# The low parts of the layer-1 output weights: from VectorE to GpSimd at the change of layer

## The chip, the cores and the metric

The kernel runs on one core of one Trainium2 chip. The core has TensorE (matmuls; PE in the profile), VectorE (DVE), ScalarE (ACT), GpSimd (POOL), SyncE (SP), which issues transfers here, and 16 DMA engines. The metric is the device time of one execution in microseconds; lower is better.

## The reference

Two layers of attention are applied to x of 32 items x 128 positions x 512 features, each with a residual: x = x + layer0(x), then x = x + layer1(x). A layer normalises x, forms 16 heads of queries and one shared head of keys and values, adds a null key and a bias, masks causally, takes the softmax, and ends with the output product and a normalisation:

```python
xn = layernorm(x, g_in)
q = (xn @ Wq).reshape(b, n, H, DH).transpose(0, 2, 1, 3) * scale
kv = xn @ Wkv
...
attn = jax.nn.softmax(sim, axis=-1)
out = jnp.einsum('bhij,bjd->bhid', attn, v)
out = out.transpose(0, 2, 1, 3).reshape(b, n, INNER)
out = out @ Wo
return layernorm(out, g_out)
```

Layer 1 also brings q and k of each head to unit length (`l2norm`), and its bias comes from a small network over relative positions. The output weights Wo are 1024 x 512 in each layer. Everything is float32.

## The kernel before

Work goes in steps, one item in each. In step n the engines work on several items at once: item n (scores, softmax, first half of the attention), item n+1 (projections, transposes of q and k), item n-1 (rest of the attention, output product, statistics of y), and items n+2, n+3 and n-2 (normalising x, loading, finishing y). Items 0 to 31 of layer 0 are followed by items 0 to 31 of layer 1 without a break; the steps around the change of layer are written out straight, the others are a hardware loop. There are no planner and no priorities: each engine has its own list of stages in `step`, and runs it strictly in that order. `on(d, stage, ...)` calls a stage for item n+d. Stages wait on semaphores of other engines.

Every float32 product is made of three matmuls on a high and a low part: high x high, high x low, low x high. The weights' parts are made once for each layer. For the output weights ScalarE copies `wo_raw` to the rounded high part `wo_h` (8 pieces of 128 x 512, line 602), and another engine forms the low part, `wo_l = wo_raw - wo_h`, in 8 subtractions. TensorE uses both in `output` (line 1218), in the order of pieces 0 to 7, which it enters with two waits on `wo_ready`: one before piece 0 and one before piece 4.

In layer 0 GpSimd forms `wo_l` ahead of the first step (line 485). In layer 1 VectorE does it (line 775) in `next_output`, in the step in which item 31 of layer 0 passes its output product (item n-1) and item 0 of layer 1 is item n: the first half after `split_pt` of group 1, the second half at the end of the step. ScalarE has its own `next_output` with the copies, at about the same places of its list.

The names that come up below:
- GpSimd: `masked_bias` (`bias_g`, lines 501 and 503) adds the key mask to the bias that VectorE then adds to the scores; `normalise` (`p_sb`, 511 and 513) multiplies the exponentials by the inverse sum `rden`; `norms` clamps (`ssc`, 524) and takes the power -1/2 (`rnorm`, 527) for q and k in layer 1; `inverse_deviations` (`rstd`, 535).
- VectorE: `scores` (`s_sb`), `split_qt` (`qt_l`), `split_xt` (`xt_l`, 857), `split_v` (`v_l`), `q_scale_out` (`q_nat`, 877), which scales the projections by `rnorm` and frees their bank, `y_finish` (`y_out`, 990).
- ScalarE: `split_qt` (`qt_h`), `split_xt` (`xt_h`), the exponentials (`p_raw`).
- TensorE: `project` in three parts (`bank_q`). The third uses the bank of the first, and so waits until `q_nat` of the first part has been made. `transpose_p` waits for `p_sb`.

GpSimd's list of a step, before the change:

```python
on(0, masked_bias, 3)
on(0, normalise, 0)
on(1, norms, 0)
on(1, norms, 1)
on(0, normalise, 1)
on(1, norms, 2)
on(0, normalise, 2)
on(0, normalise, 3)
on(1, masked_bias, 1)
on(1, masked_bias, 0)
inverse_deviations(at)
on(1, masked_bias, 2)
```

Of the kernel before, what the change touches and what calls it, by code (L numbers as in the profile page):

```python
# [5 lines left out]
ALU = mybir.AluOpType  # L6
ACT = mybir.ActivationFunctionType
AX = mybir.AxisListType
F32 = mybir.dt.float32
# [5 lines left out]
B = 32  # L15
# [7 lines left out]
OC = INNER // P  # L23
# [67 lines left out]
def is_item(m, layer, b):  # L91

    return isinstance(m[1], int) and m == (layer, b)
# [7 lines left out]
def stream(e, step, between=None):  # L101


    def straight(first, last):
        for n in range(first, last):
            if between:
                between(n)
            step(lambda d, n=n: ((n + d) // B, (n + d) % B) if 0 <= n + d < N else None)

    straight(-3, FIRST)  # L110
    for layer in range(LAYERS):
        with e.Fori(FIRST, LAST + 1) as i:
            step(lambda d: (layer, i + d))
        straight(layer * B + LAST + 1, (layer + 1) * B + FIRST if layer + 1 < LAYERS else N + 2)


def build(nc, x, bias0, cond, mask0, mask1, g_in, null_bias, wq, wkv, wo, g_out, q_scale, k_scale,
# [8 lines left out]
    with ExitStack() as ctx:  # L126
        def sb(name, shape, dt=F32):
            return ctx.enter_context(nc.sbuf_tensor(name, shape, dt))
# [4 lines left out]
        def sem(name):  # L133
            return ctx.enter_context(nc.semaphore(name))
# [7 lines left out]
        wo_h = sb("wo_h", [P, OC, D], F32R)  # L142
        wo_l = sb("wo_l", [P, OC, D], F32R)
        wq_raw = sb("wq_raw", [P, KC, QKV])
        wo_raw = sb("wo_raw", [P, OC, D])
# [99 lines left out]
        wo_h_ready = sem("wo_h_ready")  # L245
        wo_ready = sem("wo_ready")
# [162 lines left out]
        def _(e):  # L409
# [9 lines left out]
            def net_deviation(ve):  # L419
                e.wait_ge(net_step, ve)  # L420
                e.tensor_tensor(rstd[:, 0:1], var_eps[:, 0:1], minus_half[:, 0:1], ALU.pow).then_inc(net_step, 1)
# [9 lines left out]
            def causal_masks():  # L431
                e.memset(causal[:, :], 0.0)
                e.memset(causal_low[:, :], 0.0)
                e.memset(causal_up[:, :], 0.0).then_inc(causal_ready, 1)
                e.wait_ge(causal_ready, 1)
                e.affine_select(out=causal[:, :], in_=causal[:, :], compare_op=ALU.is_ge, fill=-BIG, base=0,
                                pattern=[[-1, P]], channel_multiplier=1)
                e.affine_select(out=causal_low[:, :], in_=causal_low[:, :], compare_op=ALU.is_ge, fill=-BIG,
                                base=HALF, pattern=[[-1, P]], channel_multiplier=1)
                e.affine_select(out=causal_up[:, :], in_=causal_up[:, :], compare_op=ALU.is_ge, fill=-BIG,  # L440
                                base=-HALF, pattern=[[-1, HALF]], channel_multiplier=1).then_inc(causal_ready, 1)
                e.wait_ge(causal_ready, 2)
                e.tensor_copy(causal_low[HALF:P, :], causal[HALF:P, :]).then_inc(causal_ready, 1)
                e.wait_ge(causal_ready, 3)
                e.tensor_copy(causal_up[0:HALF, :], causal[0:HALF, 0:HALF]).then_inc(causal_ready, 1)
                e.wait_ge(causal_ready, 4)

            def place_nulls():

                e.memset(mask_row[:, 0:2], 0.0)  # L450
                e.wait_ge(small_loaded, 16 * SMALL_LOADS)
                placed = 0
                for layer in range(LAYERS):
                    for blocks in blocks_of(layer, slice(0, P)):
                        last = e.memset(blocks[:, :, :, 1], -BIG)
                last.then_inc(nulls_placed, 1)
                for layer in range(LAYERS):
                    for pair in range(2):
                        rows = slice(pair * HALF, (pair + 1) * HALF)
                        of_pair = null_bias_sb[rows, layer, :].rearrange("p (g r e) -> p r g e", g=G, r=2)  # L460
                        for blocks in blocks_of(layer, rows):
                            placed += 1
                            e.wait_ge(nulls_placed, placed)
                            e.tensor_copy(blocks[:, :, :, 0], of_pair[:, pair, :, :]).then_inc(nulls_placed, 1)
                e.wait_ge(nulls_placed, placed + 1)

            def mask_bias0():
# [7 lines left out]
                                               seen[:, :].unsqueeze(1).broadcast_to([P, 2, keys]), ALU.add)  # L475
                last.then_inc(causal_ready, 1)

            def between(n):
                if n == -2:
                    causal_masks()  # L480
                    place_nulls()
                if n == -1:
                    for c in range(OC):
                        e.wait_ge(wo_h_ready, c + 1)
                        last = e.tensor_tensor(wo_l[:, c, :], wo_raw[:, c, :], wo_h[:, c, :].bitcast(F32), ALU.subtract)  # L485
                    last.then_inc(wo_ready, 2)
                    net_deviation(VE2)
                    mask_bias0()

# [47 lines left out]
            def step(at):  # L537
                def on(d, stage, *which):
                    if at(d) is not None:
                        stage(at(d), *which)  # L540
# [6 lines that stand above are left out]
                on(1, norms, 2)  # L547
                on(0, normalise, 2)
                on(0, normalise, 3)
                on(1, masked_bias, 1)  # L550
                on(1, masked_bias, 0)
                inverse_deviations(at)
                on(1, masked_bias, 2)
            stream(e, step, between)


# [177 lines left out]
        def _(e):  # L734
# [23 lines left out]
            def project_weights(layer, p):  # L758
# [9 lines left out]
                                                  in1=wq_h[:, c, lo:hi].bitcast(F32),  # L768
                                                  op0=ALU.mult, op1=ALU.subtract)
                last.then_inc(wq_ready[p], 1)  # L770

            def output_weights(layer, half):
                for c in range(4 * half, 4 * half + 4):
                    e.wait_ge(wo_h_ready, OC * layer + c + 1)
                    last = e.tensor_tensor(wo_l[:, c, :], wo_raw[:, c, :], wo_h[:, c, :].bitcast(F32), ALU.subtract)
                last.then_inc(wo_ready, 1)

            def net_norm(pre, st, mv, ve, rstd_step, cen, gain, g):

# [213 lines left out]
            def step(at):  # L993
                def on(d, stage, *which):
                    if at(d) is not None:
                        stage(at(d), *which)

                on(1, split_xt)
                on(1, start_weights)
                on(0, scores, 0)  # L1000
                on(0, maxima, 0)
                on(0, scores, 1)
                on(-2, y_center)
                on(0, maxima, 1)
                on(0, sums, 0)
                on(1, q_sums, 0)
                on(0, scores, 2)
                on(0, split_v)
                on(0, maxima, 2)
                on(1, q_scale_out, 0)  # L1010
                on(1, next_weights, 0)
                on(1, q_sums, 1)
                on(-2, y_finish)
                on(0, scores, 3)
                on(2, ln_apply)
                on(2, start_first_part)
                on(1, start_net)
                on(0, sums, 1)
                on(1, take_mask)
                on(1, q_scale_out, 1)  # L1020
                on(1, next_weights, 1)
                on(1, q_sums, 2)
                on(0, sums, 2)
                on(0, maxima, 3)
                on(0, split_pt, 0)
                on(-1, split_ot, 1)
                on(0, start_table)
                on(1, q_scale_out, 2)
                on(1, next_weights, 2)
                on(1, split_qt, 0)  # L1030
                on(1, start_silu, [0])
                on(0, split_pt, 1)
                on(-1, next_output, 0)
                on(3, x_stats)
                on(0, sums, 3)
                on(1, split_qt, 1)
                on(1, start_silu, [1])
                on(0, split_pt, 2)
                on(-1, y_stats)
                on(1, split_kt)  # L1040
                on(1, start_silu, [2, 3])
                means_variances(at)
                on(0, split_ot, 0)
                on(0, split_pt, 3)
                on(-1, next_output, 1)

            def start_first_part(m):
                if is_item(m, 0, 0):
# [15 lines left out]
            def start_table(m):  # L1064
                if is_item(m, 0, 0):
                    net_table()

            def next_output(m, half):

                if is_item(m, 0, B - 1):  # L1070
                    output_weights(1, half)

            def next_weights(m, p):

# [6 lines left out]

            net_first_layer()
            stream(e, step, between)


# [198 lines left out]
```

## Time and profile before

| | |
|---|---|
| time, median of 3 runs | 1352.89 us (1351.42 to 1353.7) |
| the profiled execution | 1354.02 us, span 1352.2 us |
| TensorE busy | 1285.5 us, 95% of the span |
| VectorE busy | 1103.6 us, 82% |
| ScalarE busy | 860.5 us, 64% |
| GpSimd busy | 753.8 us, 56% |

The span runs from the first to the last recorded instruction; the time has some 1.8 us around it. Busy shares are means over the whole span, and the two layers differ: GpSimd takes the norms of q and k in layer 1 only. The change of layer lies at about 716 to 740 us of the span.

### The profile page before, as it was taken

The numbers are of one execution on the slowest core, as the hardware profiler recorded it, in microseconds if no ns is written. First come the engines' busy times: TensorE is split into PE (matmuls) and PEld (weight loads), VectorE is DVE, ScalarE is ACT, GpSimd is POOL, SyncE is SP. The second block draws the span as 40 slices with busy tenths as digits, with TensorE's granted clock in tenths as the row PEclk, the third lists the DMA queues.
The fourth block names the chain that finished last, engine by engine and source line by source line (L and its number), as shares of the span: only waits on it lengthen the run. The fifth ranks groups of instructions, "written<-read, shape, count | busy, mean of one in ns | idle before, by whom it ended". The sixth has DMA issues, their size and how long they took to land.

```text
span 1352.2 us, 28917 instructions
## 1 busy us (share of the span) xinstructions
PE 1285.5 (95%) x8152; PEld 1185.0 (88%) x8152; DVE 1103.6 (82%) x2964; ACT 860.5 (64%) x3245; POOL 753.8 (56%) x1332
## 2 busy tenths in 40 slices
PE   0689999999999999999999999999999999999997
PEld 0488999999999999999888999999999999999996
DVE  3657778777777877777799998999999999899985
ACT  1366666666666666666757667666666666666663
POOL 1734444444444444444466677767766776776673
PEclk9799999999999999999999999999999999999999
DMA  5761111111011111101101011011101101110101
GB/s 153 218 147 49 47 47 36 34 47 47 23 47 47 38 32 47 47 23 47 48 24 48 25 47 47 31 39 47 47 23 47 47 27 43 47 45 24 47 32 40
DMA packets 45347, 67.46 MB, mean 50 GB/s; under 512 B 8832, under 2 KB 17024, under 8 KB 45312
## 3 DMA queue, kind: packets, MB, share of 16 engines
q1 hardware_dynamic: 43504, 64.66, 15.8%
q10 hardware_dynamic: 1808, 2.39, 0.5%
q8 instruction: 15, 0.25, 0.1%
q14 instruction: 20, 0.16, 0.0%
HBM read 48.16 MB, written 18.87 MB: 50 GB/s over the span
## 4 chain that ended last, share of the span: by engine, by line
PE 88%; DVE 4%; DMA 2%; POOL 2%; issue 1%; SPq 1%; ACT 1%; POOLq 0%; DVEq 0%; ACTq 0%
PE bank_q L1093 29%; PE bank_y L1218 24%; PE bank_s L1093 12%; PE bank_o L1093 10%; PE bank_p L1185 6%; PE bank_t L1158 4%; PE bank_t L1126 3%; SPq L323 1%; DMA x_in<-in_x 1%; DMA wo_raw<-in_L_cond_Wo 1%; POOL wo_l L485 1%; PE bank_t L1163 1%; DVE wq_l L766 0%; DVE qt_l L901 0%; SPq L364 0%
## 5 line engine op out<-in xcount | busy, mean ns | idle before, releaser
L655 ACT ACTIVATE p_raw<-s_sb,neg_m 128x130 f32<-128x130 f32 (+1 forms) x1024 | 371.9, 366 | 141.9 <-DVE neg_m L959 139.8
L511 POOL TENSOR_TENSOR p_sb<-p_raw,rden 128x256 f32<-128x256 f32 x256 | 158.0, 617 | 358.5 <-DVE rden L965 358.4
L1093 PE MATMUL bank_q<-wq_h,xt_h 128*128 128x384 f32 x768 | 268.6, 350 | 5.2 <-ACT q_nat L616 3.3
L1093 PE MATMUL bank_q<-wq_h,xt_l 128*128 128x384 f32 x768 | 260.5, 339 | 0.0
L1093 PE MATMUL bank_q<-wq_l,xt_h 128*128 128x384 f32 x768 | 260.4, 339 | 0.0
L501 POOL TENSOR_TENSOR bias_g<-bias,mask_row 128x260 f32<-128x260 f32 x256 | 178.5, 697 | 111.0 <-DVE s_sb L952 109.3
L1218 PE MATMUL bank_y<-wo_h,ot_h 128*128 128x512 f32 x512 | 219.0, 428 | 0.0
L1218 PE MATMUL bank_y<-wo_h,ot_l 128*128 128x512 f32 x512 | 202.2, 395 | 0.0
L1218 PE MATMUL bank_y<-wo_l,ot_h 128*128 128x512 f32 x512 | 202.0, 394 | 0.0
L655 ACT ACTIVATION_READ_ACCUMULATOR p_raw<-s_sb,neg_m 128x1 f32 x1024 | 192.3, 188 | 0.0
L952 DVE TENSOR_TENSOR s_sb<-bank_s,bias_g 128x392 f32<-128x392 f32 x256 | 143.1, 559 | 38.9 <-PE bank_s L1093 38.9
L969 DVE TENSOR_TENSOR pt_l<-bank_p,pt_h 128x384 fp32r<-128x384 f32 x256 | 140.8, 550 | 36.6 <-ACT pt_h L662 36.6
L627 ACT ACTIVATE qt_h<-bank_t 128x512 fp32r<-128x512 f32 x128 | 76.7, 599 | 126.3 <-PE bank_t L1158 126.3
L1093 PEld LDWEIGHTS bank_q<-wq_h,xt_h 128*128 128x128 f32 x768 | 145.2, 189 | 7.7 <-issue 4.5
L1093 PEld LDWEIGHTS bank_q<-wq_l,xt_h 128*128 128x128 f32 x768 | 145.6, 190 | 0.0
L1093 PEld LDWEIGHTS bank_q<-wq_h,xt_l 128*128 128x128 f32 x768 | 145.0, 189 | 0.0
L1093 PE MATMUL bank_s<-kt_h,qt_h 128*128 128x260 f32 (+1 forms) x512 | 144.9, 283 | 0.0
L1093 PE MATMUL bank_s<-kt_l,qt_h 128*128 128x260 f32 (+1 forms) x512 | 143.4, 280 | 0.0
L1093 PE MATMUL bank_s<-kt_h,qt_l 128*128 128x260 f32 (+1 forms) x512 | 143.1, 280 | 0.0
L1185 PE MATMUL bank_p<-ident,p_sb 128*128 128x128 f32 x768 | 126.6, 274 | 6.3 <-DVE pt_l L969 4.3
L527 POOL TENSOR_TENSOR rnorm<-ssc,minus_half 128x6 f32<-128x6 f32 (+1 forms) x96 | 125.1, 1303 | 8.0
L975 DVE SCALAR_TENSOR_TENSOR ot_l<-bank_o,null_v_col,ot_h 128x512 fp32r<-128x512 f32 x128 | 95.7, 748 | 35.2 <-ACT ot_h L667 28.1
(118 smaller groups left out, 3137.1 us busy)
## 6 DMA issues: line engine op xcount, KB each, us to landing
x_in<-in_x SPq DMA_DIRECT2D x32, 256.0 KB, 2.7
x_res<-in_x SPq DMA_DIRECT2D x32, 256.0 KB, 2.6
x_mid<-y_out SPq DMA_DIRECT2D x32, 256.0 KB, 2.0
x_in<-x_mid SPq DMA_DIRECT2D x32, 256.0 KB, 2.8
x_res<-x_mid SPq DMA_DIRECT2D x32, 256.0 KB, 2.7
out_x<-y_out SPq DMA_DIRECT2D x32, 256.0 KB, 2.0
wq_raw<-in_L_cond_Wq SPq DMA_DIRECT2D x4, 768.0 KB, 9.0
wo_raw<-in_L_cond_Wo SPq DMA_DIRECT2D x1, 2048.0 KB, 9.1
```

The source lines that it names most:

```text
L501: e.tensor_tensor(low_blocks(to), low_blocks(of), mask_row[:, :].unsqueeze(1).broadcast_to([P, 2, LOW]), ALU.add)
L511: e.tensor_tensor(to[:, 0:2 * P].rearrange("p (e j) -> p e j", e=2), low_blocks(of)[:, :, 2:LOW], r[:, 0:2, :].broadcast_to([P, 2, P]), AL ...
L527: e.tensor_tensor(rnorm[:, first:first + n], ssc[:, first:first + n], minus_half[:, 0:n], ALU.pow)\
L627: e.activation(qt_h[:, 2 * half:2 * half + 2, :, :], bank_t[:, :].rearrange("p (g u t) -> p g u t", g=2, u=2), ACT.Copy).then_inc(qt_h_rea ...
L655: last = e.activation(p_raw[:, g % 2, lo:hi], s_sb[:, g % 2, lo:hi], ACT.Exp, bias=neg_m[:, h:h + 1], accum_out=esum[:, h:h + 1])
L952: e.tensor_tensor(s_sb[:, g % 2, :], bank_s[g % 2][:, 0:GW], bias_g[:, g % 2, :], ALU.add)\
L969: e.tensor_tensor(pt_l[:, g, :], bank_p[:, 0:PW], pt_h[:, g, :].bitcast(F32), ALU.subtract)\
L975: e.scalar_tensor_tensor(out=ot_l[:, cs, :], in0=bank_o[:, :].rearrange("p (c t) -> p c t", c=4), scalar=null_v_col[:, :], in1=ot_h[:, cs, ...
L1093: last = e.matmul(out, a, b, start=(k == 0), stop=(k == len(passes) - 1))
L1158: last = e.transpose(t[:, c // 2, c % 2, :, :], q_nat[:, k * P:(k + 1) * P], ident[:, :])
L1185: last = e.transpose(bank_p[:, cols], p_sb[:, g % 2, cols], ident[:, :])
L1218: last = e.matmul(bank_y[:, :], a[:, c, :], b[:, c, :], start=(c == 0 and k == 0), stop=(c == OC - 1 and k == 2))
```

## The change

The eight subtractions for layer 1 leave VectorE's list and enter GpSimd's, in the same step: the first half after the last `normalise`, the second half at the end of the step, after the masked bias of group 2. The function that forms a half is the same in layer 0, where it is called twice in a row in place of the loop; there the first half now raises `wo_ready` by itself.

```diff
+            def output_weights(layer, half):
+                for c in range(4 * half, 4 * half + 4):
+                    e.wait_ge(wo_h_ready, OC * layer + c + 1)
+                    last = e.tensor_tensor(wo_l[:, c, :], wo_raw[:, c, :], wo_h[:, c, :].bitcast(F32), ALU.subtract)
+                last.then_inc(wo_ready, 1)
+
+            def next_output(m, half):
+
+                if is_item(m, 0, B - 1):
+                    output_weights(1, half)
+
             def between(n):
...
                 if n == -1:
-                    for c in range(OC):
-                        e.wait_ge(wo_h_ready, c + 1)
-                        last = e.tensor_tensor(wo_l[:, c, :], wo_raw[:, c, :], wo_h[:, c, :].bitcast(F32), ALU.subtract)
-                    last.then_inc(wo_ready, 2)
+                    output_weights(0, 0)
+                    output_weights(0, 1)
                     net_deviation(VE2)
                     mask_bias0()
...
                 on(0, normalise, 2)
                 on(0, normalise, 3)
+                on(-1, next_output, 0)
                 on(1, masked_bias, 1)
                 on(1, masked_bias, 0)
                 inverse_deviations(at)
                 on(1, masked_bias, 2)
+                on(-1, next_output, 1)
             stream(e, step, between)
```

On VectorE `output_weights`, `next_output` and its two calls go:

```diff
                 on(0, split_pt, 1)
-                on(-1, next_output, 0)
                 on(3, x_stats)
...
                 on(0, split_ot, 0)
                 on(0, split_pt, 3)
-                on(-1, next_output, 1)
```

## Rows read from the trace of the kernel before

**Rows 1.** The page, busy time of each engine and its share of the span.
```profile
PE 1285.5 (95%) x8152; PEld 1185.0 (88%) x8152; DVE 1103.6 (82%) x2964; ACT 860.5 (64%) x3245; POOL 753.8 (56%) x1332
```

**Rows 2.** Busy time by stretch: PE, PEld, DVE, ACT, POOL, clock, DMA.
```profile
715.73:739.43 23.70, 20.42 (x129) 18.31 (x128) 22.65 (x56) 16.92 (x58) 13.78 (x24) 1.00 0.12 34
739.43:759.33 19.90, 19.90 (x129) 18.44 (x129) 17.86 (x48) 13.10 (x50) 14.02 (x24) 1.00 0.13 44
```

**Rows 3.** The chain that ended last, 690 to 770 us: start, us, what.
```profile
720.76 2.46 DVE wo_l L775 x4
...
723.90 0.58 DVE qt_l L901
...
730.34 0.60 DVE xt_l L857
...
735.20 1.38 POOL rnorm L527
...
737.22 2.38 PE bank_q L1093 x12
```

**Rows 4.** Waits of TensorE, 700 to 765 us: total, times, longest.
```profile
PE bank_q L1093 <- DVE xt_l L857: 1.7, 1, 1.7
PE bank_t L1163 <- DVE qt_l L901: 1.5, 1, 1.5
```

**Rows 5.** The tile wo_l: ns minimum/median/maximum, first and last start.
```profile
L485 POOL TENSOR_TENSOR wo_l<-wo_raw,wo_h x8: 1258/1269/1282, 43.1 to 51.8; 128x512 fp32r<-128x512 f32 x8
```

**Rows 6.** Timeline of ScalarE: start, us, instruction, idle before and releaser.
```profile
720.07 2.18 ACT L602 ACTIVATE wo_h<-wo_raw 128x512 fp32r<-128x512 f32 x4
722.15 0.58 ACT L627 ACTIVATE qt_h<-bank_t 128x512 fp32r<-128x512 f32 x1
...
726.92 2.19 ACT L602 ACTIVATE wo_h<-wo_raw 128x512 fp32r<-128x512 f32 x4
```

**Rows 7.** Timeline of GpSimd at the change of layer.
```profile
723.98 0.61 POOL L511 TENSOR_TENSOR p_sb<-p_raw,rden 128x256 f32<-128x256 f32 x1 [4.26 <-DVE rden L965]
...
727.02 0.71 POOL L535 TENSOR_TENSOR rstd<-var_eps,minus_half 128x2 f32<-128x2 f32 x1
731.49 0.69 POOL L501 TENSOR_TENSOR bias_g<-bias,mask_row 128x260 f32<-128x260 f32 x1 [3.76 <-DVE s_sb L952]
...
732.62 0.70 POOL L501 TENSOR_TENSOR bias_g<-bias,mask_row 128x260 f32<-128x260 f32 x1
...
733.94 0.62 POOL L511 TENSOR_TENSOR p_sb<-p_raw,rden 128x256 f32<-128x256 f32 x1 [0.21 <-DVE rden L965]
...
734.88 0.23 POOL L524 TENSOR_SCALAR ssc<-ss 128x6 f32<-128x6 f32 x1
```

**Rows 8.** Lines of GpSimd, shapes apart: busy us, mean ns, idle before.
```profile
L511 POOL TENSOR_TENSOR p_sb<-p_raw,rden 128x256 f32<-128x256 f32 x256 | 158.0, 617 | 358.5 <-DVE rden L965 358.4
...
L513 POOL TENSOR_TENSOR p_sb<-p_raw,rden 128x128 f32<-128x128 f32 x256 | 103.3, 403 | 0.0
```

**Rows 9.** Timeline of all engines: VectorE with two SBUF operands, GpSimd beside it.
```profile
735.00 0.35 DVE L932 TENSOR_TENSOR v_l<-v_raw,v_h 128x64 fp32r<-128x64 f32 x2
...
737.54 0.74 DVE L990 SCALAR_TENSOR_TENSOR y_out<-y_out,rstd,x_res 128x512 f32<-128x512 f32 x1
...
737.78 0.59 POOL L524 TENSOR_SCALAR ssc<-ss 128x6 f32<-128x6 f32 x1 [1.21 <-DVE ss L867]
```

**Rows 10.** Waits of TensorE elsewhere, and stretches with their granted clock.
```profile
676.51 0.87 PE L1185 MATMUL bank_p<-ident,p_sb 128*128 128x128 f32 x3 [3.23 <-DVE pt_l L969]
...
1327.89 0.90 PE L1185 MATMUL bank_p<-ident,p_sb 128*128 128x128 f32 x3 [2.00 <-POOL p_sb L513]
...
675.50:676.00 0.50, 0.00 (x0) 0.00 (x0) 0.50 (x3) 0.50 (x2) 0.50 (x1) 0.93 0.07 16
676.50:677.00 0.50, 0.49 (x3) 0.48 (x3) 0.50 (x2) 0.50 (x4) 0.00 (x0) 0.50 0.00 0
679.00:679.50 0.50, 0.50 (x3) 0.28 (x1) 0.50 (x2) 0.00 (x0) 0.00 (x0) 0.65 0.00 0
```

More of the change, by code:

```diff
@@ L770, in project_weights @@
                 last.then_inc(wq_ready[p], 1)
[L772 to L776, printed above, removed]
             def net_norm(pre, st, mv, ve, rstd_step, cen, gain, g):
@@ L1066, in start_table @@
                     net_table()
-            def next_output(m, half):
-                if is_item(m, 0, B - 1):
-                    output_weights(1, half)
             def next_weights(m, p):
```

## The prediction

> **What bounds the kernel now.** I read the page first, then the steps one by one, then the chain of waits where the layers change, and last the engines' timelines there. The page has TensorE busy for 95% of the span, VectorE 82%, GpSimd 56% [rows 1]. That average says little about this change, which touches one step in 64. A common step of layer 1 (from one item's output matmuls to the next item's) lasts 19.90 us with TensorE busy through all of it; GpSimd works 14.02 us of such a step. The step with the eight VectorE subtractions lasts 23.70 us, TensorE is busy for 20.42 of it and VectorE for 22.65 [rows 2]. So it costs about 3.8 us more than its neighbour, and everything that the change can win or lose is TensorE's idle time there: in the steps after it TensorE has none, so what it loses is not given back.
>
> The chain of waits runs through VectorE there. It passes both groups of four subtractions (2.46 us for the first, the second alike), then goes through GpSimd's inverse norm (rnorm) to TensorE's third projection at 737.22 [rows 3]. TensorE's two waits are 1.5 us for qt_l and 1.7 us for xt_l, each queued on VectorE behind four subtractions [rows 4]. The chain's later part matters as much: from 732.6 on GpSimd's queue (mask the bias, normalise, clamp, inverse norm) sets when the third projection starts.
>
> **The change, part by part.** Removed from VectorE: eight subtractions, twice 2.46 us of the chain [rows 3]. Added to GpSimd: the same eight at about 1.27 us; the eight of layer 0 follow one another in (51.8 - 43.1) / 7 = 1.24 us, so four take 4.96 us [rows 5]. Nothing else moves: ScalarE's copies, TensorE's order, the waits and the DMAs stay. In layer 0 the first half is now announced by itself, 40 us before its first use, which is worth nothing.
>
> *What VectorE gives back.* The first wait does not shrink by 2.46 us, because the next thing late is ScalarE: its own four copies to wo_h stand in front of qt_h, which ends at 722.73 [rows 6]. qt_l can follow at once and end at about 723.4 in place of 724.5 [rows 3], a gain of 1.1 us. Carried through ScalarE (kt_h, ot_h, pt_h), its second four copies go from 726.92 to about 725.85, and xt_h behind them ends about 728.5 (2.19 us of copies [rows 6], then about 0.6 as for qt_h). VectorE, now free, makes xt_l directly behind it in 0.60 us, done at about 729.2 in place of 730.94 [rows 3]. So the first projection of the next step starts 1.7 us earlier. That is all that removing the VectorE work can bring, since ScalarE's copies stay where they are.
>
> *What GpSimd takes.* Its queue is in order, so I lay the chain end to end. The last normalisation of the step starts at 723.98 because its divisor stood behind 2.46 us of subtractions; it can now start at 721.52. Then, with durations from the timeline of before [rows 7]:
> normalise plus two masked biases, 727.02 - 723.98 = 3.04 us, with the first four subtractions after the normalise, 4.96 us: to 729.52. The copies wo_h they need end by 722.25 [rows 6], so they do not wait. Inverse deviations, 0.71 us: to 730.23. The masked bias of group 2, which needs VectorE's first scores (possible from 729.55, 0.56 us): 732.62 - 731.49 = 1.13 us, to 731.36. The second four subtractions, 4.96 us: to 736.32. Then what stood at 732.62, the bias of group 3, the first normalise, the clamp and the inverse norm up to 736.58 [rows 3], which is 3.96 us with a wait of 0.21 in it, so 3.75 us: to 740.07.
> Against 736.58 that is **3.5 us later**, with GpSimd busy without a gap for 18.5 us. Behind it wait q_nat on VectorE and, behind that, the third projection: 737.22 becomes 740.7. The gain of 1.7 us at the first projection is inside this number: TensorE merely waits longer afterwards. As a check by sums: a step has 14 us of GpSimd work, 9.9 us are added, and 24 us do not fit into 19.9.
>
> The two waits of 4.26 and 3.76 us that GpSimd shows in this step [rows 7] seem to hold the new work. They are mostly made by the VectorE subtractions, though, and go with them.
>
> The price of a subtraction beside layer 1's other work is not shown. Lower end: two-operand work on GpSimd grows from 0.403 us at 128 elements to 0.617 at 256 [rows 8], which would make about 1.05 at 512; with 0.05 of overlap, 1.0 apart, the loss shrinks by 8 x 0.24 = 1.9 us to 1.6. I take the measured 1.24. Upper end: VectorE instructions that read two SBUF operands disturb GpSimd. A clamp of GpSimd takes 0.23 us by itself, but a like one 0.59 when it starts while VectorE's 0.74 us y_out with two SBUF operands runs [rows 7, 9]. In the second group's time VectorE has four such instructions, the low part of v; two of them take 0.35 us [rows 9], so with the other two alike GpSimd may lose up to 0.7 us more; I take 0.3 and keep 0 to 0.7. VectorE's own delay by them is hidden: it waits for the inverse norm until 740 anyway.
>
> The Trainium skill, SBUF — State Buffer, section "Who interferes with whom", has a rule here: a VectorE instruction with two SBUF inputs and a GpSimd instruction that reads SBUF share a port pair, and the second to start waits for the whole of the first. The clamp agrees (0.59 for 0.23); by that rule the four instructions interleave with four subtractions and GpSimd loses their 0.7 us, so the loss before any clock effect would be 4.2 us and not 3.8.
>
> *The clock.* From xt_l to the third projection TensorE now takes 737.22 - 730.94 = 6.3 us [rows 3]; starting at 729.2 it would be there at 735.5, and it starts at 740.7: 5.2 us of waiting. It comes in two pieces. The normalise of group 0 ends where the clamp now begins, 734.88 [rows 7], 3.5 us later: 738.4. The transposes of p and the scores behind it take about 1 us of the 2.3 left to 740.7, so some 1.2 us of waiting lie behind them and 4 us in one piece in front. The two waits of before were 1.5 and 1.7 us, and the granted clock of that step is 1.00 [rows 2, 4]. Elsewhere, around a wait of 3.23 us, the granted clock fell to 0.50, 1.2 in place of 2.4 GHz, at about 675.9 and came back at about 679.3; the three transposes behind that wait took 0.87 us. Behind a wait of 2.00 us they took 0.90, so at the lower level too [rows 10]. So I expect it to fall here. The first 2.4 us of such a stretch can lie in the waits around the short transposes and scores (738.4 to 740.7), and a stretch as the one shown, some 3.4 us, costs at most half of that, 1.7 us, when all of it is work. Bounds 0 (hidden) and 2.5 (a second stretch follows, since TensorE is sparse in the first); I take 1.1.
>
> **Sum.** 3.5 + 0.3 + 1.1 = 4.9 us. The profiled execution took 1354.02 us with a span of 1352.2, so it would become 1357.1 of span and 1358.9 in all; the median of the runs shown is 1.1 us below that execution, so 1352.89 + 4.9 = **1357.8 us**, 0.36% slower. A measurement of this kernel can tell about 0.2%, 2.7 us, from no change.
>
> **Rivals.**
> The forecast, 1357.8, with its own range of 1356.5 to 1359.8: chance 0.58.
> *The clock stays up.* Then 3.5 to 4.2 us, about 1356.7. For it: 1.5 and 1.7 us passed without a fall. Against: 2.00 us did not. 0.14.
> *The subtractions are cheaper there than in layer 0*, at the lower end of 1.0 us; TensorE's wait falls toward 2 us and the clock may hold. 1.6 to 2.7 us, 1354.5 to 1355.6, inside 0.2%. For it: the slope of smaller instructions. Against: eight measured ones. 0.10.
> *GpSimd hides them* (the other side). If the queue reaches the bias of group 3 no later than TensorE needs it, only VectorE's gain is left: 1.7 us at the first projection, 1351.2. It decides at (9.9 - 3.5) / 8 = 0.8 us for a subtraction: below that the third projection is no later than now. Against: 1.24. For: the 8.0 us of GpSimd waits. 0.07, and even this is within 0.2%; a gain over 2.7 us would need a stall taken off that I do not see.
> *The lateness spreads*: the low clock lasts over a second stretch, or the next step's norms queue up behind a late GpSimd as well. 7 to 9 us, 1361. For it: a step leaves GpSimd 6 us of slack only, broken into short waits. Against: once q_nat is out, all that follows stands to it as before. 0.11.
>
> Slower by over 0.2%: 0.58 + 0.14 + 0.11, less a little at the edge, 0.81. Within: 0.15. Faster: 0.04. The range of 1354.2 to 1361.0 reaches from the cheap subtractions to the spread and leaves about 0.2 outside.
>
> **What would show it.** Right: GpSimd without a gap from about 721.5 to 740; TensorE waiting about 0.5 us at the transpose of k and 1.1 at the first projection, then about 4 us for p_sb and over 1 for q_nat; the step at 27 us or more; a stretch of 0.50 clock around 737 to 743; later steps at 19.7 to 20.0. Wrong: GpSimd subtractions near 1.0 us or 0.8; or the third projection not waiting for the inverse norm; or GpSimd's second four placed where nothing waits. The weakest term is the clock's.

## The result and the profile after

The kernel with the change takes 1357.81 us (median of 5 runs, 1357.53 to 1359.53), the kernel before, run beside it, 1352.36 us (5 runs, 1351.42 to 1353.7): ratio 1.0043 [1.0028, 1.0057], so 0.43% slower, where 1357.8 us, 0.36% slower, was forecast. The profiled execution took 1357.53 us with a span of 1355.8, 3.5 us more than the one of before. By the medians it is 5.4 us. The two figures part mostly at the kernel before: its profiled execution, 1354.02 us, lies 1.7 us above the median of the five, while the one of the change lies 0.3 us below its own.

The page's busy line and the busy time by stretch (columns as in [rows 2]) for the same two steps:

```profile
PE 1285.8 (95%) x8152; PEld 1184.3 (87%) x8152; DVE 1102.6 (81%) x2956; ACT 859.8 (63%) x3245; POOL 761.8 (56%) x1340
```

```profile
715.52:743.20 27.68, 22.26 (x128) 19.67 (x128) 21.40 (x49) 17.01 (x58) 24.15 (x33) 0.94 0.12 36
743.20:763.11 19.91, 19.91 (x130) 18.45 (x129) 17.82 (x48) 13.09 (x50) 13.43 (x23) 1.00 0.10 35
```

The page shows next to nothing: VectorE lost eight instructions, GpSimd gained eight, and the shares stand as in [rows 1]. The stretch shows all of it. The step at the change of layer grew by 4.0 us (27.7 for 23.7 in [rows 2]); GpSimd, busy for 13.8 us of it before, is now busy for 24.15. The next step is as long as before (19.9 us in these stretches; 19.7 in the table below, which counts to the next output matmul itself), so nothing is given back. The mean granted clock of the step fell from 1.00 to 0.94.

The chain that ended last, in order of time (start, us, what):

```profile
721.31 0.61 POOL p_sb L520
...
722.24 5.02 POOL wo_l L481 x4
...
730.10 0.69 POOL bias_g L510
...
733.67 2.52 POOL wo_l L481 x2
736.18 0.64 POOL bias_g L510
...
738.43 1.36 POOL rnorm L536
...
739.81 0.57 DVE q_nat L882
...
740.42 2.95 PE bank_q L1091 x12
```

In [rows 3] this chain went back and forth between VectorE and GpSimd. Now it runs almost wholly on GpSimd, from the last normalise (721.31) to the inverse norm, then through q_nat to the third projection. GpSimd's timeline shows the same without a gap of more than 0.1 us from 721.31 to 739.78; these are its two new blocks and what stands behind the second:

```profile
722.24 5.02 POOL L481 TENSOR_TENSOR wo_l<-wo_raw,wo_h 128x512 fp32r<-128x512 f32 x4
...
731.16 5.03 POOL L481 TENSOR_TENSOR wo_l<-wo_raw,wo_h 128x512 fp32r<-128x512 f32 x4
736.14 0.69 POOL L510 TENSOR_TENSOR bias_g<-bias,mask_row 128x260 f32<-128x260 f32 x1
...
738.43 1.35 POOL L536 TENSOR_TENSOR rnorm<-ssc,minus_half 128x6 f32<-128x6 f32 x1
```

TensorE's waits between 700 and 775 us (total, times, longest):

```profile
PE bank_p L1183 <- POOL p_sb L522: 3.9, 1, 3.9
...
PE bank_t L1161 <- DVE qt_l L906: 0.5, 1, 0.5
PE bank_q L1091 <- DVE xt_l L862: 0.5, 1, 0.5
PE bank_o L1091 <- DVE pt_l L974: 0.4, 1, 0.4
PE bank_q L1091 <- DVE q_nat L882: 0.2, 1, 0.2
```

The waits of 1.5 and 1.7 us in [rows 4] have shrunk to 0.5 each, as VectorE is free. In their place stands one of 3.9 us: the transposes of p wait for `p_sb`, which is queued on GpSimd behind the second block of four.

VectorE's timeline over the second block:

```profile
733.61 1.44 DVE L937 TENSOR_TENSOR v_l<-v_raw,v_h 128x64 fp32r<-128x64 f32 x2
734.97 1.94 DVE L940 TENSOR_TENSOR v_l<-v_raw,v_h 64x64 fp32r<-64x64 f32 x2
...
739.81 0.56 DVE L882 TENSOR_TENSOR q_nat<-bank_q,rnorm 128x384 f32<-128x384 f32 x1 [2.25 <-POOL rnorm L536]
```

In the kernel before, the four subtractions for v took 0.80 us at this place, 0.35 for the first two [rows 9] and 0.45 for the others:

```profile
735.27 0.45 DVE L935 TENSOR_TENSOR v_l<-v_raw,v_h 64x64 fp32r<-64x64 f32 x2
```

Beside GpSimd's block they take 3.4 us, while the block keeps its 5.03. VectorE pays nothing for it in the end: it still waits 2.25 us for rnorm.

The Trainium skill, SBUF — State Buffer, section "Who interferes with whom", has a VectorE instruction with two SBUF inputs and a GpSimd instruction that reads SBUF exclude one another on a shared port, and the second to come waits for the whole of the first. VectorE's 3.4 us for 0.8 agree; that GpSimd would lose the length of the four to VectorE is not seen here (5.03 beside them, 5.02 without).

TensorE's clock in windows around the end of the wait for `p_sb` and the third projection:

```profile
738.00:738.50 0.50, 0.30 (x2) 0.30 (x3) 0.00 (x0) 0.26 (x1) 0.42 (x3) 0.84 0.00 0
738.50:739.00 0.50, 0.50 (x4) 0.50 (x3) 0.00 (x0) 0.50 (x4) 0.50 (x1) 0.50 0.00 0
...
741.50:742.00 0.50, 0.50 (x4) 0.50 (x4) 0.50 (x2) 0.00 (x0) 0.42 (x2) 0.75 0.00 0
742.00:742.50 0.50, 0.50 (x4) 0.50 (x4) 0.50 (x3) 0.00 (x0) 0.50 (x1) 1.00 0.25 94
```

It fell to 0.50 (1.2 in place of 2.4 GHz) just as the wait of 3.9 us ended, and came back 3.4 us later, within the third projection.

### The profile page after: what moved, and what is told of

It is laid out like the page before. It is cut to its first block, busy times and chain, and to the rows that moved or that the text cites. A ratio compares the mean times of both kernels' runs of the same rounds, so it can differ in the third digit from the quotient of the medians.

```text
span 1355.8 us, 28916 instructions
## 1 busy us (share of the span) xinstructions
PE 1285.8 (95%) x8152; PEld 1184.3 (87%) x8152; DVE 1102.6 (81%) x2956; ACT 859.8 (63%) x3245; POOL 761.8 (56%) x1340
## 4 chain that ended last, share of the span: by engine, by line
PE 88%; DVE 4%; POOL 3%; DMA 2%; SPq 1%; issue 1%; ACT 1%; POOLq 0%; DVEq 0%; ACTq 0%
PE bank_q L1091 29%; PE bank_y L1216 24%; PE bank_s L1091 12%; PE bank_o L1091 10%; PE bank_p L1183 6%; PE bank_t L1156 4%; PE bank_t L1124 3%; POOL wo_l L481 1%; SPq L323 1%; DMA x_in<-in_x 1%; DMA wo_raw<-in_L_cond_Wo 1%; PE bank_t L1161 1%; DVE wq_l L777 0%; DVE qt_l L906 0%; SPq L364 0%
## 5 line engine op out<-in xcount | busy, mean ns | idle before, releaser
L673 ACT ACTIVATE pt_h<-bank_p 128x384 fp32r<-128x384 f32 x256 | 122.4, 478 | 3.1 <-PE bank_p L1183 3.1
```

The costliest lines, as they stand in the source:

```text
L673: e.activation(pt_h[:, g, :], bank_p[:, 0:PW], ACT.Copy).then_inc(pt_h_ready[g], 1)
```

## The experiments

The theory: the step is long because the second block of four stands on GpSimd's in-order queue ahead of the bias, the normalise and the inverse norm that the third projection needs; the clock adds to it. Rivals: the block hurts by holding VectorE at the shared port (B); the loss is all the clock's (C); the work costs the same wherever it stands on GpSimd (D). The measure that tells most is the length of the step at the change of layer, from the first output matmul to the next item's, on TensorE's timeline of each run; the step after it shows what was passed on. "Low clock" is the length of the 0.50 stretch at this place. Steps and low clock are those of the profiled execution. The ratios are formed over all executions and are not the quotients of the medians.

| kernel | median us | ratio to before | step | next step | low clock us |
|---|---|---|---|---|---|
| before | 1352.36 | | 23.70 | 19.74 | 0 |
| the change | 1357.81 | 1.0043 [1.0028, 1.0057] | 27.69 | 19.73 | 3.4 |
| e1 first half only | 1355.98 | 1.0021 [1.0012, 1.003] | 26.81 | 19.75 | 6.8 |
| e2 second half only | 1360.11 | 1.0048 [1.0034, 1.0062] | 29.10 | 19.73 | 3.4 |
| e3 second half in 256 | 1359.68 | 1.0042 [1.0028, 1.0056] | 29.10 | 19.76 | 6.8 |
| e4 TensorE kept busy | 1363.02 | 1.007 [1.0056, 1.0084] | 28.90 | 20.36 | 6.8 |
| e5 kept busy, mended | 1357.85 | 1.0024 [1.0013, 1.0034] | 27.19 | 19.74 | 0 |
| e6 shared out | 1354.06 | 1.0001 [0.999, 1.0012] | 23.84 | 19.74 | 0 |
| e7 no low parts | 1352.61 | 0.9992 [0.9983, 1.0001] | 22.04 | 19.74 | 0 |
| e8 second half later | 1358.9 | 1.0025 [1.0016, 1.0034] | 22.50 | 25.05 | 3.4 |
| e9 first half alone | 1352.91 | 0.9987 [0.9976, 0.9998] | 22.52 | 19.76 | 0 |
| e10 in pieces | 1354.38 | 1.0001 [0.9992, 1.001] | 23.02 | 20.60 | 0 |
| e11 the change again | 1359.01 | 1.0042 [1.0028, 1.0056] | 28.90 | 19.76 | 6.8 |
| e12 as e5 | 1358.32 | 1.0036 [1.0024, 1.0048] | 27.19 | 19.76 | 0 |

The runs were made beside the kernel before on the same chip, which had 1353.01 us beside e1 to e4, 1354.72 beside e5, e6, e8 and e9, and 1353.81 beside e7 and e10 to e12. The diffs are against the changed kernel.

**The first half only.**

```diff
 (GpSimd)
-                on(-1, next_output, 1)
 (VectorE)
                 on(0, split_pt, 3)
+                on(-1, next_output, 1)
```

> Only the first half on GpSimd, the second half on VectorE as before. Theory (the second half on GpSimd is the loss, because it stands in front of the bias of group 3, the normalise and the inverse norm): GpSimd's first half ends about 727.5 us and delays nothing that anyone waits for; VectorE's second half again stands in front of xt_l, which ends about 730.2 against 730.9 before. The third projection starts 0.6 us earlier than before, the step lasts about 23.1 us, the time is 0.6 us below before (0 to -1.5), no fall of the clock. Rival A (the first half is the loss, by the late masked biases and inverse deviations): 2 us or more above before. Rival B (VectorE held back by GpSimd's long instructions on a shared port): about 1 us above before, from the first half's share.

Step 26.81 where 23.1 was expected, and the time 3.0 us above before instead of 0.6 below, so a miss. VectorE's timeline, then GpSimd's beside it:

```profile
729.49 4.05 DVE L785 TENSOR_TENSOR wo_l<-wo_raw,wo_h 128x512 fp32r<-128x512 f32 x4
```

```profile
730.16 0.89 POOL L512 TENSOR_TENSOR bias_g<-bias,mask_row 128x132 f32<-128x132 f32 x1
731.02 1.13 POOL L510 TENSOR_TENSOR bias_g<-bias,mask_row 128x260 f32<-128x260 f32 x1
...
732.96 1.15 POOL L544 TENSOR_TENSOR rstd<-var_eps,minus_half 128x2 f32<-128x2 f32 x1
```

The first block on GpSimd pushes the masked biases to where VectorE makes its own four subtractions. Both sides slow down: VectorE's four take 4.05 us for 2.46 [rows 3], GpSimd's biases 0.89 and 1.13 for 0.45 and 0.69, rstd 1.15 for 0.71 [rows 7]. TensorE then waits 3.2 us for xt_l in place of 1.7, and the first projection after it takes 4.21 us at the low clock where the next two take 2.14 and 2.16. So the slowing that rival B names exists, on both engines; this run says nothing clean on the first half's own price.

**The second half only.** The mirror: `next_output` for half 0 back on VectorE, half 1 on GpSimd.

> Only the second half on GpSimd, the first half on VectorE as before. Theory: GpSimd's second half runs from about 732.0 to 736.9, the inverse norm ends about 740.7 against 736.6 before, so the third projection is 4.1 us late, the clock falls and costs some 0.5 more: step about 28.2 us, time 4.6 us above before (3.9 to 6), no better than the whole change. Rival A: at most 1 us above before. Rival B: about 2.5.

From the inverse norm of the step before to this one's it takes 27.73 us, 4.0 more than before (23.7, from the first line below to the one of 735.20 in [rows 3]). The first line is of the kernel before, the others of this run:

```profile
711.51 1.35 POOL L527 TENSOR_TENSOR rnorm<-ssc,minus_half 128x6 f32<-128x6 f32 x1
```

```profile
712.39 1.35 POOL L536 TENSOR_TENSOR rnorm<-ssc,minus_half 128x6 f32<-128x6 f32 x1
...
740.12 1.35 POOL L536 TENSOR_TENSOR rnorm<-ssc,minus_half 128x6 f32<-128x6 f32 x1
```

TensorE's waits of this run:

```profile
PE bank_p L1194 <- POOL p_sb L522: 3.4, 1, 3.4
PE bank_t L1172 <- DVE qt_l L916: 1.5, 1, 1.5
PE bank_q L1102 <- DVE xt_l L872: 1.1, 1, 1.1
PE bank_q L1102 <- DVE q_nat L892: 1.0, 1, 1.0
```

The whole loss of the change is there with half of the change, and VectorE's 1.5 us for qt_l has come back as well, as the theory says. The size is a miss: the step is 29.10 us where 28.2 was expected, and the time 7.1 us above before where 3.9 to 6 was. Here the low clock lies on the third projection, which takes 3.6 us (742.12 to 745.70) in place of 2.2; the 1.4 us of that and the 4.0 of the queue make the 5.4 that the step grew by.

**The second half in pieces of 256 columns**, so that VectorE finds a way in between them more often.

```diff
+                width = D // 2 if layer and half else D
                 for c in range(4 * half, 4 * half + 4):
                     e.wait_ge(wo_h_ready, OC * layer + c + 1)
-                    last = e.tensor_tensor(wo_l[:, c, :], wo_raw[:, c, :], wo_h[:, c, :].bitcast(F32), ALU.subtract)
+                    for lo in range(0, D, width):
+                        cols = slice(lo, lo + width)
+                        last = e.tensor_tensor(wo_l[:, c, cols], wo_raw[:, c, cols], wo_h[:, c, cols].bitcast(F32), ALU.subtract)
```

> The whole change, with each of the second half's four subtractions cut into two of 256 columns. Theory: GpSimd's total work stays, 4.6 to 5.0 us, and with it the late third projection: step 27.2 to 27.7 us, time 3.2 to 4 us above before by the profile, as the change. VectorE's four low parts of v are held for less, 1 to 2 us in place of 3.4, without any effect. Rival B (the holding of VectorE is the loss): the loss falls by 1.4 us or more, to about 2.

GpSimd's and VectorE's timeline of this run:

```profile
734.07 5.56 POOL L484 TENSOR_TENSOR wo_l<-wo_raw,wo_h 128x256 fp32r<-128x256 f32 x8
```

```profile
736.52 1.15 DVE L941 TENSOR_TENSOR v_l<-v_raw,v_h 128x64 fp32r<-128x64 f32 x2
737.59 1.44 DVE L944 TENSOR_TENSOR v_l<-v_raw,v_h 64x64 fp32r<-64x64 f32 x2
```

VectorE is held less (2.6 us for its four in place of 3.4; 1 to 2 was expected), and the loss does not shrink: GpSimd's block is 0.53 us longer (5.56 for 5.03), and the way from inverse norm to inverse norm is 0.53 us longer (27.66 for 27.13). What counts is GpSimd's length, and B falls for the change itself, where VectorE waits 2.25 us for the inverse norm after its four are done. The step of 29.10 lies above what either expected, since the clock stayed low for 6.8 us this time, and the time, 6.7 us above before, does so too.

**TensorE kept busy through the wait**, by 16 matmuls whose result is not used:

```diff
+            def keep_busy(m):
+                if is_item(m, 1, 1):
+                    product(bank_t[:, :], [(xt_h[:, 0, :], wq_h[:, 0, 0:D])] * 16)
 ...
                 on(1, project, 1)
+                on(0, keep_busy)
                 on(0, transpose_p, 0)
```

The first try had `is_item(m, 1, 0)`, which puts them one step too early:

> The whole change, and 16 matmuls of 128x512 more on TensorE in that one step, into a bank that is free then and whose result nobody reads, between the second projection and the wait for p_sb: 3.7 us of work in the 3.9 us of waiting. Theory: the granted clock stays at 1.00 through the step, the chain over GpSimd stays, the third projection takes 2.2 us in place of 2.8: step about 27.1 us against 27.7, time 0.6 us below the change, about 3.0 above before by the profile. Rival C (the clock is the larger part of the loss in the runs without a profile, where the change was 5.5 above before): at most 2 us above before.

They made that earlier step 3.7 us longer (24.12 for 20.43), and the wait for `p_sb` was still 3.8 us: nothing follows for the theory. Mended, and then run once more beside the change itself:

> The run before put the 16 extra matmuls one step too early, in front of the change of layer's own wait; here they stand in the step with the 3.9 us wait for p_sb. Theory: the granted clock stays at 1.00 from 734 to 745 us, the third projection takes 2.2 us in place of 2.8, the chain over GpSimd stays: step 27.1 us (27.69 with the change, 23.70 before), time 3 to 3.6 us above before in the runs without a profile as well. Rival C (the clock is the larger part of what the change cost, 5.5 us by the medians): 2 us above before or less.

> The change with the 16 extra matmuls again, beside the change itself on the same chip, to see what the clock costs in runs without a profile. Theory: 3 to 3.6 us above before, 0.5 to 1.7 us less than the change. Rival C: less than half of the change's loss.

TensorE's timeline of the mended kernel, and of the change run again beside the second of them:

```profile
738.78 0.55 PE L1183 MATMUL bank_p<-ident,p_sb 128*128 128x128 f32 x3 [0.21 <-POOL p_sb L522]
...
741.00 0.45 PE L1091 MATMUL bank_q<-wq_h,xt_h 128*128 128x384 f32 x1 [1.03 <-DVE q_nat L882]
```

```profile
739.25 0.90 PE L1183 MATMUL bank_p<-ident,p_sb 128*128 128x128 f32 x3 [3.86 <-POOL p_sb L522]
...
741.48 0.69 PE L1091 MATMUL bank_q<-wq_h,xt_h 128*128 128x384 f32 x1
```

With TensorE busy the clock stays at 1.00 and the step is 27.19 us in both profiled executions. That is 3.5 us over before with no clock in it, which ends rival C: most of the loss is the queue's. By the medians the two runs lie 3.1 and 4.5 us above before, where 3 to 3.6 was expected. Of the six executions of e12 three, the profiled one among them, took 1357.4 to 1357.5 us at a mean granted clock of 0.990, and three 1359.1 to 1359.7 us at 0.987; where the clock was low in those is not on record. The third projection starts 2.22 us behind the transposes of p in both kernels (741.00 - 738.78, 741.48 - 739.25 = 2.23), so the low clock over the scores costs nothing: it only eats the wait of 1.03 us for q_nat. What it costs is in the projection itself.

> The change itself, on the same chip as the run with the extra matmuls. Theory: step 27.1 us plus 0.5 to 1.7 us of lower clock, depending on when the clock falls: 27.6 to 28.8; time 4 to 5.5 us above before.

The same code as the change gives a step of 28.90 this time, as the low clock lasts 6.8 us and the third projection, from 741.48 to the next output at 745.47, 4.0 us in place of 2.2. In the first profile it was 2.8. So the clock's price differs between executions: 27.69 - 27.19 = 0.5 and 28.90 - 27.19 = 1.7 us. The medians of e11 and e12 differ by 0.7 us, but their intervals overlap.

**The subtractions shared out**, two and two: VectorE makes 0, 1 and 4, 5, GpSimd 2, 3 and 6, 7, with a semaphore `wo_dve` of its own for VectorE's.

```diff
 (VectorE)
                 on(0, sums, 3)
+                on(-1, next_output, (0, 1))
 ...
                 on(0, split_pt, 3)
+                on(-1, next_output, (4, 5))
 (GpSimd)
                 on(0, normalise, 3)
-                on(-1, next_output, 0)
+                on(-1, next_output, (2, 3))
 ...
                 inverse_deviations(at)
+                on(-1, next_output, (6, 7))
                 on(1, masked_bias, 2)
-                on(-1, next_output, 1)
```

> The eight subtractions shared out so that each group of two lies in a wait: VectorE makes pieces 0 and 1 behind the statistics of x and the sums (while ScalarE's copies hold qt_h up anyway) and 4 and 5 at the end of the step (while ScalarE's copies hold xt_h up); GpSimd makes 2 and 3 behind the last normalise and 6 and 7 behind the inverse deviations, in front of the masked bias of group 2. TensorE waits for both engines' halves. Theory: step about 22.3 us against 23.70, time 1.4 us below before (0.5 to 1.8), no fall of the clock in that step. Rival B (a shared port lengthens both engines' two-operand work wherever they meet, as in the run with the first half only): 4 and 5 on VectorE and the masked biases on GpSimd take up to twice as long, xt_l comes 0.6 us late, step 23 us or more, time as before.

Step 23.84, as before, where the theory had 22.3. The timeline of VectorE, and of GpSimd beside it:

```profile
722.25 1.68 DVE L787 TENSOR_TENSOR wo_l<-wo_raw,wo_h 128x512 fp32r<-128x512 f32 x2
```

```profile
722.41 0.97 POOL L521 TENSOR_TENSOR p_sb<-p_raw,rden 128x256 f32<-128x256 f32 x1 [1.81 <-DVE rden L982]
723.35 0.84 POOL L523 TENSOR_TENSOR p_sb<-p_raw,rden 128x128 f32<-128x128 f32 x1
```

VectorE's two take 1.68 us, and 1.90 in the second half (half of 2.46, so 1.23, alone), and GpSimd's normalise beside them 0.97 and 0.84 for 0.62 and 0.40 [rows 8]. In the second half a masked bias takes 0.91 for 0.46 and rstd 1.15 for 0.71, so GpSimd's queue loses 1.7 us in all, about what the step lies above the theory's 22.3. Here the rival was right: dividing the work makes both engines do two-operand work at the same time, and what is won by the shorter queue goes there.

**The second half behind the first norms of the next step.**

```diff
                 on(1, norms, 0)
+                on(-2, next_output, 1)
                 on(1, norms, 1)
 ...
-                on(-1, next_output, 1)
```

> The whole change, but GpSimd's second half stands behind the inverse norm of part 0 of the next step. Theory (the loss is what the second half is put in front of): the third projection is no longer late, it starts 1.4 us earlier than before; the stall goes to the transposes of q, which wait for the inverse norm of part 1, about 2.3 us later than before; step about 26 us, time 2 to 3.5 us above before. Rival D (five more us of GpSimd work cost the same wherever they stand): step 27.2 us or more, as the change.

The step is 22.50, and the third projection no longer waits for the block. The theory had the stall in this step, with 26 us; it falls into the next one, which is 25.05. Together they are 47.55 us, 4.1 over before (43.44); the change has 47.42. By the medians the time is 4.2 us above before, where 2 to 3.5 was expected. TensorE now stands 3.5 us before the transposes of q:

```profile
PE bank_t L1156 <- issue: 3.5, 1, 3.5
```

The profile names no releaser there ("issue"). That it is the norms behind the block follows from VectorE, whose q_nat waits 2.80 us for them and ends at 746.84, just before the transposes start at 746.94:

```profile
738.98 5.64 POOL L481 TENSOR_TENSOR wo_l<-wo_raw,wo_h 128x512 fp32r<-128x512 f32 x4
```

```profile
741.20 1.05 DVE L857 TENSOR_SCALAR xn<-x_in,mean_var,rstd 128x512 f32<-128x512 f32 x1
...
742.25 1.23 DVE L949 TENSOR_SCALAR mask_row<-mask 128x128 f32<-128x128 uint8 x1
746.28 0.56 DVE L882 TENSOR_TENSOR q_nat<-bank_q,rnorm 128x384 f32<-128x384 f32 x1 [2.80 <-POOL rnorm L536]
```

The mechanism is as the theory has it, the price is rival D's: at this second place, too, a block of four costs 4 us and more (with 5.64 us for the block itself and 3.4 us of low clock in it).

**What the halves cost by themselves.** In e9 GpSimd makes the first half and nobody the second; in e7 nobody makes either (TensorE then waits for `wo_h` in their place).

> First half on GpSimd as in the change; the second half's low parts are left out in layer 1 on both engines (the output product uses the old low parts there). Theory: the first half on GpSimd costs nothing, so step 22.0 to 22.4 us against 23.70 and time 1.4 us below before (0.5 to 2); GpSimd's masked biases keep 0.70 and 0.45 us since VectorE has no two-operand work beside them. Rival A (the first half is part of the loss): step 24 us or more.

> All eight low parts of layer 1 left out on both engines (the output product of layer 1 uses layer 0's low parts). It shows the most that taking the work off both queues can bring, and what the first half on GpSimd costs by itself, against the run with the first half alone (step 22.52 us, 0.13% below before). Theory: step 22.0 to 22.3 us, since VectorE's scores no longer wait for GpSimd's late masked bias; time 1.5 to 2 us below before. If the step is below 21.5, the first half on GpSimd costs more than I hold.

Steps of 22.52 and 22.04. So the first block costs the step 0.5 us, where nothing was expected, and the second 27.19 - 22.52 = 4.7 us at full clock, nearly the whole of its 5.03. All eight on VectorE cost 23.70 - 22.04 = 1.7 us: no change of who makes them could win more. In the time e7 is not clear of no change, 0.9992 [0.9983, 1.0001].

**In pieces.** GpSimd makes 0 to 3 where the change has them and 5, 6, 7 one at a time behind norms 0, normalise 1 and normalise 2 of the next step; VectorE makes 4 behind `split_pt` 3; TensorE waits for each piece.

> Pieces 0 to 3 on GpSimd as in the change, piece 4 on VectorE at the end of the step, pieces 5, 6 and 7 on GpSimd one by one in the next step: behind the inverse norm of part 0, behind the normalise of group 1 and behind that of group 2; TensorE waits for 6 and 7 singly. Theory: a step leaves GpSimd three waits of 1.2 to 1.8 us, and single pieces fit into them: the two steps together 43.0 us (22.9 and 20.1) against 43.44 before and 47.4 with the change, time 0.4 us below before (1 below to 0.5 above). Rival D (five more us of GpSimd work cost the same wherever they stand): 45 us or more.

Steps of 23.02 and 20.60, together 43.62 against 43.44, where 43.0 was expected: 3.8 of the change's 4.0 us are gone (47.42 for its two steps), and no gain is left. Ratio 1.0001 [0.9992, 1.001]. The pieces are not free: against e9, whose two steps are 42.28 us, pieces 4 to 7 cost 1.3 us here, and 4.7 as one block on GpSimd with the clock up (e5, 46.93). No version that makes all eight beats the kernel before.

## Why the prediction was right, point by point

- **VectorE gives back 1.1 and 1.7 us**: right. The wait at the transpose of k is 0.5 us, the first projection starts at 729.14 (forecast 729.2; this trace runs 0.2 us earlier here). The wait there, 1.1 in the forecast, appears as 0.4 for pt_l and 0.5 for xt_l. That removing the VectorE work can bring 1.7 us and no more is what e7 shows.
- **GpSimd's queue, 3.5 us**: right, and it is the cause. The inverse norm ends at 739.78 (forecast 740.07, with the 0.2 us 739.86); from inverse norm to inverse norm it is 3.4 us longer. e5 and e12 give 3.5 us with the clock held up, e2 shows it with the second half alone, e3 that it follows GpSimd's length, e7 and e9 that it is the second block. The forecast's check by sums (24 us do not fit into 19.9) gives only the direction: the step without any of the eight is 22.04 us, not 19.9, and the one with 24.15 us of GpSimd work lasted 27.7.
- **The port, +0.3 us for GpSimd**: mis-sized; it was 0 (5.03 us beside v_l, 5.02 elsewhere). The cost went to VectorE, which had 2.25 us to spare. Where GpSimd was beside longer VectorE work it did lose (e1, e6), and in e8 its block took 5.64 us.
- **The clock, +1.1 us**: right that it falls, and where; the size is not one number. In the profiled execution it cost 0.58 us, the third projection's 2.79 (740.42 to 743.21) less the 2.21 of before (737.22 to 739.43): the first 2.1 us of the stretch lay over the transposes and scores (forecast 2.4). In e11 it cost 1.7. The forecast lies between, inside its bounds of 0 and 2.5. For the profiled execution the sum is 3.4 + 0 + 0.6 = 4.0 us, which is what the step grew by; for e11 it is 3.5 + 1.7 = 5.2.
- **The sum, 4.9 us**: between those two, and inside the 3.8 to 7.7 us that the interval of the ratio leaves for the 5.4 of the medians. That the forecast met the median of 1357.81 to the tenth is luck: it added 4.9 us to 1352.89, the median of three executions of before, and the five that were run beside the change have 1352.36 and a difference of 5.4. How often the low clock lasts 3.4 us and how often 6.8 stays open. Other places have such stretches too (the one at 676 us in [rows 10] lasts 3.4 us in before and 6.8 in e12, the one at 1328 is missing in e12), so the time of an execution without a trace does not show it.
- **The wait in two pieces, 4 and 1.2 us**: the first right (3.9); the second is 0.2, because the scores ahead of it run at the low clock and fill it. With the clock up it is 1.03 (e5). The forecast had counted on this in the clock's price, but listed the 1.2 us wait beside a low clock that fills it.
- **The rivals.** Subtractions of 1.0 us: no, 1.25. GpSimd hides them: no; it would need 0.8 us each. The lateness spreads: half of its condition came true, the low clock did last 6.8 us in e11, but that step is only 5.2 us longer and not 7 to 9; the other half did not, as the next step is 19.73 and 19.76. The clock stays up: true only where TensorE was given work, and then the change is still 0.24% [0.13, 0.34] and 0.36% [0.24, 0.48] slower (e5, e12).

## What to carry to other kernels

Idle time of an engine is worth something only where its own queue is not on the path: lay out its list end to end with the added work and look at what stands behind it, since waits that the removed work had caused vanish with that work. A block of four behind which nothing could pass cost 4.7 of its 5.0 us at full clock; the same four pieces set singly between other stages, one of them on VectorE, cost 1.3. Before moving anything, leave it out: here that showed 1.7 us of the step as the most that could be won.

## What was not expected of the hardware

- Instructions with two SBUF operands on VectorE and GpSimd slow each other both ways when both have a row of them: 2.46 to 4.05 us for VectorE's four beside GpSimd's 0.45 to 0.89, 0.69 to 1.13 and 0.71 to 1.15 (e1). The last is an instruction of 128 x 2 elements. Four short ones of VectorE beside GpSimd's long ones pay alone: 0.80 to 3.4 us, with GpSimd at 5.03 for 5.02.
- VectorE instructions of the kind TENSOR_SCALAR are held by GpSimd's block as well: in e8 xn takes 1.05 us for 0.54 and mask_row 1.23 for 0.20, and with the change var_eps (128 x 2) 0.87 for 0.17 in most steps. pt_l, with one operand in PSUM, keeps 0.55 us beside the first block, with 0.54 before. In e8, where y_out, xn and mask_row run beside it, the block itself takes 5.64 us.
- The same code at the same place had the clock at 0.50 for 3.4 us in one execution and for 6.8 in another, worth 1.2 us of the step (27.69 and 28.90).
